# Attention with relative positions: two of four probability tiles transposed by VectorE and moved by DMA, and the first batch prepared by matmuls

### What is the reference?

```python
x = x + linear_attention_block(layernorm(x))   # first
x = x + experts(layernorm(x))                  # second: low-rank experts, 2 of 8
x = x + attention(layernorm(x))                # third, below
x = x + experts(layernorm(x))                  # fourth

def attention(x):          # 16 heads of 8, 512 positions
    Q, K, V = heads(x @ Wq.T + bq), heads(x @ Wk.T + bk), heads(x @ Wv.T + bv)
    rel_pos = arange(L)[None, :] - arange(L)[:, None] + 127   # gathered from 255 rows of 8
    scores = einsum('bhld,bhrd->bhlr', Q, K) / sqrt(8)
    scores = scores + einsum('bhld,lrd->bhlr', Q, relative_k[rel_pos])
    attn = softmax(scores, axis=-1)
    out = einsum('bhlr,bhrd->bhld', attn, V) + einsum('bhlr,lrd->bhld', attn, relative_v[rel_pos])
    return out.transpose(0, 2, 1, 3).reshape(B, L, D) @ Wo.T + bo
```

### What does the change do?

Two things are changed at once.

- Turning: TensorE transposes only tiles 0 and 1 of a step (8 pieces of 128x128, not 16), kept by ScalarE and VectorE (one each). Tiles 2 and 3 are transposed by VectorE within blocks of 32x32 into the tile TD, and 16 DMAs a step on SyncE's queue, each of 32 partitions with 1 KB, move the blocks between groups of partitions into PT, whose layout is changed to fit. TensorE waits for them ahead of the relative values. The two DMAs of a query copy for the next batch stand in the same queue, ahead of a step's 16. The reciprocals are taken for two tiles at once, and the order of the loop on TensorE, VectorE and ScalarE is changed.
- First batch: its queries no longer go through DRAM. GpSimd builds eight selection matrices, TensorE multiplies the queries by them, and VectorE masks the results from PSUM into QR. The third layer norm is interleaved with the end of the experts, batch by batch, and its first projections start when batch 0 alone is normalised. GpSimd makes the other three prepared tiles of batch 0.

```diff
-        PT = sb("PT", [P, SLOTS, NCHUNK, NROW, 2 * P])
+        PT = sb("PT", [P, SLOTS, 2, NROW, NROW, NCHUNK, QUAD])
+        TD = sb("TD", [P, 2, NROW, 2, NCHUNK, QUAD])
...
+        def selection(m):
+
+            return seen(PT[:, 2, 0, 0, 0, 0, 0:1], [[1, P]], offset=P * m)
...
-            for b in range(NB):
+            def query_out(b):
                 sp.wait_ge(S["proj_out"], len(PIECES) * b + 1)
-                if b:
-                    sp.wait_ge(S["qs_first"], 16 * MASKS)
-                    sp.wait_ge(S["qs_second"], 16 * MASKS)
-                    sp.wait_ge(S["qs_in"], 2 * 16 * MASKS * (b - 1)) if b > 1 else None
+                if b > 1:
+                    sp.wait_ge(S["qs_in"], 2 * 16 * MASKS * (b - 1))
                 sp.dma_start(q_all, QB[:, :]).then_inc(S["q_out"], 16)
-                sp.wait_ge(S["q_out"], 16 * (b + 1))
-                for m in range(MASKS):
-                    k, i = m // HPR, m % HPR
-                    if b:
-                        sp.wait_ge(S["qr"], HPR + MASKS * (b - 1) + m)
-                    to = XN[:, 0, :] if b else PROB[:, k, i, :]
-                    for u in range(2):
-                        head = HPR * (2 * k + u) + i
-                        sp.dma_start(to[PAIR * u:PAIR * (u + 1), :],
-                                     bass.AP(tensor=q_all.tensor, offset=head * HD * SEQ, ap=[[0, GQ], [SEQ, HD], [1, SEQ]]))\
-                            .then_inc(S["qs_in" if b else "qs_second" if k else "qs_first"], 16)
+
+            def query_copies(b, m):
+                k, i = m // HPR, m % HPR
+                if m == 0:
+                    sp.wait_ge(S["q_out"], 16 * b)
+                if b > 1 or m:
+                    sp.wait_ge(S["qr"], MASKS * (b - 1) + m)
+                for u in range(2):
+                    head = HPR * (2 * k + u) + i
+                    sp.dma_start(XN[PAIR * u:PAIR * (u + 1), 0, :],
+                                 bass.AP(tensor=q_all.tensor, offset=head * HD * SEQ, ap=[[0, GQ], [SEQ, HD], [1, SEQ]]))\
+                        .then_inc(S["qs_in"], 16)
+
+            def move(t):
+
+                p = t // 2
+                sp.wait_ge(S["spun"], 2 * (t + 1))
+                if p >= SLOTS:
+                    sp.wait_ge(S["ov"], ROUNDS * ((p - SLOTS) // 2 + 1))
+                for a in range(NROW):
+                    for g in range(NROW):
+                        sp.dma_start(PT[QUAD * a:QUAD * (a + 1), p % SLOTS, t % 2, g, 2:NROW, :, :], TD[QUAD * g:QUAD * (g + 1), t % 2, a, :, :, :])\
+                            .then_inc(S["moved_odd" if t % 2 else "moved_even"], 16)
+
+            for t in range(STEPS):
+                b, m = t // NSTEP + 1, t % NSTEP - FIRST_MASK + 1
+                if b < NB and m == -1:
+                    query_out(b)
+                if b < NB and 0 <= m < MASKS:
+                    query_copies(b, m)
+                move(t)
...
+            for m in range(MASKS):
+                pool.tensor_copy(selection(m), seen(ident[:, :], [[QUAD, 2], [0, GQ], [1, HD]], offset=PAIR * (m // HPR) + HD * (m % HPR)))\
+                    .then_inc(S["select"], 1)
...
+            pool.wait_ge(S["proj_out"], 1)
             for i in range(HPR):
-                place(0, 1, i)
+                m = pool.tensor_scalar(QKD[:, 0, :, i, :], QB[:, :].rearrange("p (t q) -> p t q", q=GQ), own_head[:, i:i + 1], None, ALU.mult)
+            m.then_inc(S["finished"], 1)
+            pool.wait_ge(S["proj_out"], 2)
+            pool.tensor_scalar(KC[:, 0, :], KF[:, 0, :], relk_last[:, 0:1], None, ALU.add).then_inc(S["finished"], 1)
+            pool.wait_ge(S["proj_out"], 3)
+            pool.tensor_tensor(VC[:, 0, :, :, :], VP[:, 0, FARC:NCHUNK, :, :], seen(relv_last[:, :], [[0, NCHUNK - FARC], [0, NH], [1, HD]]),
+                               ALU.add).then_inc(S["finished"], 1)
...
+            def mean(b):
+                pe.wait_ge(S["moe"], b + 1)
+                pe.matmul(bank(0, b), averager[:, :], X[:, b, :], start=True, stop=True).then_inc(S["mean"], 1)
+
+            def variance(b):
+                pe.wait_ge(S["sq"], 2 * NB + b + 1)
+                pe.matmul(bank(1, b), averager[:, :], SQ[:, b, :], start=True, stop=True).then_inc(S["var"], 1)
+
+            experts(0, 1, lambda b: mean(0) if b == 1 else mean(1) if b == 3 else None)
+            variance(0)
+            mean(2)
+            mean(3)
+            variance(1)
...
-                pe.wait_ge(S["pt_act"], 2 * (t + 1))
-                pe.wait_ge(S["pt_dve"], 2 * (t + 1))
+                pe.wait_ge(S["pt_act"], t + 1)
+                pe.wait_ge(S["pt_dve"], t + 1)
+                pe.wait_ge(S["moved_odd" if t % 2 else "moved_even"], 16 * MOVES * (h + 1))
...
+            def select(m):
+
+                if m == 0:
+                    pe.wait_ge(S["select"], MASKS)
+                    pe.wait_ge(S["dev"], 3 * NB)
+                    pe.wait_ge(S["proj_out"], 1)
+                elif m < NROW:
+                    pe.wait_ge(S["proj_out"], m)
+                else:
+                    pe.wait_ge(S["qr_dve"], m - NROW + 1)
+                pe.matmul(ps[:, (m + NROW - 1) % NROW, :], selection(m), QB[:, :], start=True, stop=True).then_inc(S["copied"], 1)
+
+            pe.wait_ge(S["xn"], NB + 1)
+            pe.wait_ge(S["dev"], 2 * NB + 3)
+            for to, kind in enumerate(PIECES):
+                project_piece(0, kind, to)
+            select(0)
+            variance(2)
+            select(1)
+            variance(3)
+            for m in range(2, MASKS):
+                select(m)
...
                     turn(n, 0)
                     turn(n, 1)
                 if phase == 1 and k >= 0:
+                    values(k, 0)
+                    gather(k, 0)
                     relative_values(4 * k + 2)
                     relative_values(4 * k + 3)
                 elif phase == 2 and k >= 0:
                     values(k, 1)
-                elif phase == 3 and k >= 0:
-                    values(k, 3)
+                    values(k, 2)
+                elif phase == 3:
+                    if n < STEPS:
+                        next_piece(n)
+                    if k >= 0:
+                        values(k, 3)
+                        gather(k, 1)
                 elif phase == 0:
                     if k >= 0:
                         output(k)
-                    if n < STEPS:
-                        next_piece(n)
-                if 1 <= n <= STEPS:
-                    turn(n, 2)
-                    turn(n, 3)
-                if phase == 1 and k >= 0:
-                    values(k, 0)
-                elif phase == 2 and k >= 0:
-                    values(k, 2)
-                elif phase == 3 and k >= 0:
-                    gather(k)
-                elif phase == 0 and 0 <= k + 1 < BLOCKS:
-                    relative_values(4 * k + 4)
-                    relative_values(4 * k + 5)
+                    if 0 <= k + 1 < BLOCKS:
+                        relative_values(4 * k + 4)
+                        relative_values(4 * k + 5)
...
-            def invert(n, r):
-                dve.wait_ge(S["prob"], NROW * n + r + 1)
-                dve.reciprocal(inv_sum[:, n % 2, r:r + 1], row_sum[:, n % 2, r:r + 1]).then_inc(S["inv"], 1)
+            def invert(n, pair):
+                dve.wait_ge(S["prob"], NROW * n + 2 * pair + 2)
+                both = slice(2 * pair, 2 * pair + 2)
+                dve.reciprocal(inv_sum[:, n % 2, both], row_sum[:, n % 2, both]).then_inc(S["inv"], 1)
 
             def keep(n, r):
 
                 t = n - 1
-                dve.wait_ge(S["tr"], NROW * t + r + 1)
-                dve.tensor_copy(PT[:, t // 2 % SLOTS, :, r, P * (t % 2):P * (t % 2 + 1)],
-                                ps[:, 2 * PAIRS[n % 3][2] + r % 2, :].rearrange("p (c q) -> p c q", c=NCHUNK)).then_inc(S["pt_dve"], 1)
+                dve.wait_ge(S["tr"], 2 * t + r + 1)
+                dve.tensor_copy(seen(PT[:, t // 2 % SLOTS, t % 2, 0, r, 0, 0:1], [[QUAD, NCHUNK], [NROW * NCHUNK * QUAD, NROW], [1, QUAD]]),
+                                ps[:, 2 * PAIRS[n % 3][2] + r, :].rearrange("p (c g q) -> p c g q", c=NCHUNK, g=NROW)).then_inc(S["pt_dve"], 1)
+
+            def spin(n, r):
+
+                t = n - 1
+                dve.wait_ge(S["norm"], NROW * t + r + 1)
+                if r == 2 and t > 1:
+                    dve.wait_ge(S["moved_odd" if t % 2 else "moved_even"], 16 * MOVES * (t // 2))
+                dve.transpose(seen(TD[:, t % 2, 0, r - 2, 0, 0:1], [[QUAD, NCHUNK], [2 * NCHUNK * QUAD, NROW], [1, QUAD]]),
+                              PROB[:, t % 2, r, :].rearrange("p (c a k) -> p c a k", c=NCHUNK, a=NROW)).then_inc(S["spun"], 1)
...
+            def mask(m):
+                dve.wait_ge(S["copied"], m + 1)
+                dve.tensor_tensor(QR[:, 0, m // HPR, :, m % HPR, :], ps[:, (m + NROW - 1) % NROW, :].rearrange("p (t q) -> p t q", q=GQ),
```

(169 more changed lines are left out.)

29 lines of the change are left out of this document (9 added, 20 removed).

### What did one profiled run look like?

How to read it: one execution, slowest core, us unless ns; L and a number is a source line. 1 busy time by engine, 2 the same in 40 slices (tenths; PEclk the granted TensorE clock), 3 DMA queues, 4 the chain that set the end, 5 groups by cost and what they waited for, 6 DMA issues and landing times.

```text
span 702.9 us, 22652 instructions
## 1 busy us (share of the span) xinstructions
PE 584.4 (83%) x9932; PEld 361.7 (51%) x9932; DVE 460.4 (65%) x1009; ACT 351.6 (50%) x802; POOL 364.4 (52%) x356
## 2 busy tenths in 40 slices
PE   3623969757168999999999999999999999999746
PEld 1201424343045665667666567666566676656615
DVE  1699853455347876676867657787767777766363
ACT  1952573404036555465665556656546566545240
POOL 4591450020066668565676765667756566555130
PEclk9976999969569999999999999999999999999986
DMA  6032000000400011100101100001110000000001
GB/s 170 0 60 122 1 4 0 0 1 15 119 1 17 18 48 32 33 3 4 33 19 46 32 19 3 7 29 35 45 33 3 4 3 3 4 2 3 3 1 60
DMA packets 7506, 18.17 MB, mean 26 GB/s; under 512 B 1146, under 2 KB 1208, under 8 KB 7152
## 3 DMA queue, kind: packets, MB, share of 16 engines
q1 hardware_dynamic: 6960, 16.54, 7.6%
q0 software_dynamic: 448, 0.17, 0.6%
HBM read 14.58 MB, written 2.16 MB: 24 GB/s over the span
## 4 chain that ended last, share of the span: by engine, by line
PE 75%; DVE 13%; ACT 4%; issue 3%; DMA 3%; SPq 1%; POOL 1%; DVEq 0%; POOLq 0%
PE ps L528 17%; PE ps L513 13%; PE ps L484 10%; PE ps L569 9%; PE ps L552 7%; PE ps L383 2%; PE ps L578 2%; PE ps L585 2%; PE ps L386 2%; PE ps L415 2%; DVE XN L776 2%; PE ps L445 2%; PE ps L450 1%; PE ps L446 1%; DVE QVK L788 1%
## 5 line engine op out<-in xcount | busy, mean ns | idle before, releaser
L363 POOL TENSOR_TENSOR PROB<-PROB,inv_sum 128x512 f32<-128x512 f32 x256 | 262.0, 1040 | 164.5 <-DVE inv_sum L964 164.5
L734 ACT ACTIVATE PROB<-ps,neg_max 128x512 f32<-128x512 f32 x256 | 174.4, 684 | 115.0 <-DVE neg_max L960 115.0
L960 DVE TENSOR_REDUCE neg_max<-ps 128x1 f32<-128x512 f32 x256 | 172.7, 678 | 14.6 <-PE ps L513 13.2
L970 DVE COPY PT<-ps 128x512 f32<-128x512 f32 x128 | 88.5, 691 | 91.0 <-PE ps L528 89.0
L528 PE MATMUL ps<-ident,PROB 128*128 128x128 f32 x1024 | 140.8, 280 | 3.8 <-DVE PT L970 1.7
L528 PEld LDWEIGHTS ps<-ident,PROB 128*128 128x128 f32 x1024 | 111.4, 141 | 57.3 <-POOL PROB L363 31.0
L741 ACT ACTIVATE PT<-ps 128x512 f32<-128x512 f32 x128 | 76.0, 594 | 106.0 <-PE ps L528 104.9
L513 PE MATMUL ps<-RK,QR 64*32 64x512 f32 (+11 forms) x2048 | 99.6, 491 | 16.5 <-POOL QR L353 16.5
L513 PEld LDWEIGHTS ps<-RK,QR 64*32 64x32 f32 x2048 | 32.0, 107 | 74.5 <-issue 70.6
L552 PE MATMUL ps<-PT,RV 128*32 128x64 f32 x3328 | 54.9, 220 | 7.8 <-issue 5.2
L964 DVE RECIPROCAL inv_sum<-row_sum 128x1 f32<-128x1 f32 x256 | 40.2, 157 | 29.3 <-ACT PROB L734 29.3
(11 more groups left out here) (163 smaller groups left out, 608.3 us busy)
## 6 DMA issues: line engine op xcount, KB each, us to landing
XN<-q_all SPq DMA_DIRECT2D x48, 128.0 KB
RV<-relv_all SPq DMA_DIRECT2D x1, 2560.0 KB, 13.1
PROB<-q_all SPq DMA_DIRECT2D x16, 128.0 KB
WL<-weights_in SPq DMA_DIRECT2D x1, 1060.0 KB, 10.5
X<-x_in SPq DMA_DIRECT2D x4, 256.0 KB, 4.2
q_all<-QB SPq DMA_DIRECT2D x4, 256.0 KB, 2.2
out<-X SPq DMA_DIRECT2D x4, 256.0 KB, 2.5
W<-weights_in SPq DMA_DIRECT2D x1, 708.5 KB, 13.3
```

The source lines that it names most:

```text
L363: pool.tensor_tensor(prob, prob, inv_sum[:, n % 2, r:r + 1].to_broadcast([P, SEQ]), ALU.mult).then_inc(S["norm"], 1)
L734: act.activation(PROB[:, n % 2, r, :], ps[:, bank_of(n, r), :], ACT.Exp, bias=neg_max[:, n % 2, r:r + 1], accum_out=row_sum[:, n % 2, r:r ...
L960: dve.tensor_reduce(neg_max[:, n % 2, r:r + 1], ps[:, bank_of(n, r), :], AX_X, ALU.max, negate=True).then_inc(S["max"], 1)
L970: dve.tensor_copy(PT[:, t // 2 % SLOTS, :, r, P * (t % 2):P * (t % 2 + 1)], ps[:, 2 * PAIRS[n % 3][2] + r % 2, :].rearrange("p (c q) -> p ...
```

### How long did it take before?

| what | value |
|---|---|
| time, median of 3 runs | 700.3 us (697.37 to 702.49) |
| the profiled execution's own time | 704.61 us |
| its span in the trace | 702.9 us |
| PE (TensorE matmul) busy | 584.4 us, 83% |
| DVE (VectorE) busy | 460.4 us, 65% |
| ACT (ScalarE) busy | 351.6 us, 50% |
| POOL (GpSimd) busy | 364.4 us, 52% |
| DMA queue of SyncE | 6960 packets, 16.54 MB, 7.6% of 16 engines' span |
| chain that ended last | PE 75%, DVE 13%, ACT 4%, issue 3%, DMA 3% |

### What was expected?

The prediction took TensorE to bound the loop before the change and SyncE's DMA queue after it, at about 7.0 us a step. Sum: 700 - 20 (start) + 13 (longer loop) = 693 us, range 648 to 750.

### Faster or slower?

The kernel now needs 39.0% more time.

The changed kernel takes 973.5 us (median of 4 runs, 970.7 to 976.4) against 700.9 us before: the ratio is 1.390 (95% interval 1.383 to 1.397). It is slower by 273 us. The forecast was 693 us with a range of 648 to 750.

A forecast was written before the change was run, and what follows sets the result against it.

The forecast's parts named there:

- 70 us of transposes: Attention loop, TensorE: eight transposes of 1.09 us taken out of each of 64 steps, leaving about 5.9 us a step.
- VectorE's block transpose: Attention loop, VectorE: two block transposes replace one 0.69 us copy, each costing about as much; 5.2 us a step becomes 5.6.
- The start: Before the first relative scores: selection matmuls and masks take about 8 us, not 24, and the norm runs ahead; 20 us off.
- 0.41 us for one move: SyncE's queue in the loop: each plain 32-partition copy was taken to issue in 0.41 us, 6.6 us a step for 16.
- the forecast's own sum for the queue: SyncE's queue: 6.6 us a step of moves plus 51 issues for later batches, 31 us in all; about 7.0 us a step.
- the strongest way to the other side: SyncE's queue: if a move costs the query copies' 0.61 us, 9.8 us a step and near 840 us; no chance given.
- The 13 us by which the loop was to grow: Attention loop: with the queue as limit and TensorE waiting for moves, it ends about 13 us longer; the 70 us go uncollected.
- 1 us in each four steps: TensorE after a pair's second step is turned: one transfer's landing and part of an issue train show, some 1 us.

### Why was the prediction wrong?

**The main cause.** The attention loop's length is set by SyncE's queue, which issues 16 small DMAs a step, to move transposed blocks between partitions, one after another at a mean of 0.687 us (with the query copies among them): 1075 issues took 739 us of a span of 969 us, and the queue waited for its data for 1.5 us of them. With the same bytes in 8 DMAs a step the kernel took 688.3 us, in 4 a step 615.0 us, and with the same 16 DMAs a step but 4 of them issued by ScalarE 829.2 us, against 973.5 us. (With 8 or 4 a step the blocks land in wrong partitions; these two show what issues cost and are no versions to use.) What the three have in common is fewer issues on that one queue; the bytes, and the places where the program waits, were the same in all of them.

**What was right.** The forecast said that the queue, not TensorE, would become the limit of the loop, and that TensorE would wait for the moves after the second step of a pair; both happened. It took 70 us of transposes out of TensorE's work and put TensorE at about 5.9 us a step: with 4 moves a step the loop took 6.0 us a step. That run, 615.0 us, against 678.5 us for the kernel before with only the first batch's new preparation added, puts the worth of the turned part at 63 us if its DMAs were almost free. VectorE's block transpose was taken to cost about what a copy does, 0.69 us, and took 0.70 us:

```profile
L1082 DVE STREAM_TRANSPOSE TD<-PROB x128: 696/702/712, 182.9 to 906.4; 128x512 f32<-128x512 f32 x128
```

**The start: right in its size, partly by luck.** The forecast took 20 us off: some 16 because matmuls and masks replace the round trip through DRAM (24 us down to 8), the rest because the layer norm runs ahead. With this new preparation alone the kernel was 20.8 us faster, and the first relative scores began 21.4 us earlier. The row in which batch 0's queries are written splits this, before and after:

```profile
173.02 0.75 DVE L930 TENSOR_SCALAR QB<-ps,bias_q 128x512 f32<-128x512 f32 x1 [1.75 <-PE ps L463]
...
163.69 0.75 DVE L1031 TENSOR_SCALAR QB<-ps,bias_q 128x512 f32<-128x512 f32 x1 [1.22 <-PE ps L508]
```

From there to the first relative scores 24.2 us passed before (to 197.97) and 12.1 us after (to 176.58). So the new preparation gave 12 us and the earlier norm 9 us; one part was taken 4 us too large and the other 5 us too small.

**The step that failed: 0.41 us for one move.** The forecast reasoned that plain copies of 32 partitions would issue faster than the query copies' 0.61 us, since the profile before showed 0.34 us for one store and 0.45 us each for four loads. Measured, a move held the queue for 0.59 us in the median, the next began 0.63 us after it, and with all that is in the queue the mean was 0.687 us. The store's 0.34 us was a single issue on a queue that had been resting; the same store, issued in the changed kernel between moves, took 0.53 us. The loads are another matter: at the start of the changed kernel they took 0.45 us each again, four in a row, so not every issue in a train costs 0.6 us, and what sets the difference was not tried. The train that resembled the moves in its price was that of the 16 query copies, 0.61 us each, and the forecast had set it aside as another kind of copy. Among the moves shape and size did not matter: 32 KB, 64 KB and 128 KB took 0.59, 0.60 and 0.60 us in the median. At 0.61 us the forecast's own sum for the queue comes to 10.2 us a step, 9.8 for the moves and 0.5 for the query copies, against the 7.0 that it used. The forecast named this case as the strongest way to the other side and left it outside its range.

**That case was also priced too low.** It was put near 840 us. By the same sum, 0.20 us more for each of 1024 moves is 205 us more than 693, about 898 us. (The 13 us by which the loop was to grow are also a little less than the forecast's own terms give: 16 groups of steps at 1 us each are 16 alone.) The rest up to 973 lies in the queue as well: it needed 11.5 us a step and not 10.2. 1075 issues at 0.61 us would be 656 us; they took 739. A move follows the last at 0.63 us, and 63 of the 1024 take 1.0 to 1.8 us, 50 us in all above the median; that brings the mean to 0.687 us with all that is in the queue. What makes an issue long was not tried; it stays open.

**How the wait spreads.** A queue that falls behind holds more than the one matmul that reads its data. TensorE waited 206.9 us for the landings, and VectorE 180.7 us for the moves to free the tile that it transposes into; behind these two ScalarE waited 503.0 us for row maxima:

```profile
ACT PROB L816 <- DVE neg_max L1062: 503.0, 137, 15.9
POOL PROB L395 <- DVE inv_sum L1067: 287.4, 92, 13.2
PEld ps L598 <- issue: 280.6, 50, 12.0
PE ps L598 <- DMA PT<-TD: 206.9, 32, 11.9
DVE TD L1082 <- DMA PT<-TD: 180.7, 42, 7.0
```

The longest of these, ScalarE's 503.0 us, is a symptom; the chain that ended last names the queue. So is TensorE's clock: granted at 0.79 between 400 and 500 us with its gaps, and at 1.00 in the same stretch with 4 moves a step, where the gaps are gone. The same 9564 recorded matmuls kept TensorE busy for 605.7 us in the changed kernel and for 520.6 us with 4 moves a step.

**Enough issues removed is not all.** With 8 moves a step (688.3 us) the queue had 54 us of waits left within the loop and so was not always the limit, but the time was still 73 us above that with 4. TensorE waited 54.7 us, up to 4.7 us at a time, for the last moves of a pair, against 8.8 us with 4; most of the remainder is TensorE's busy time, 546.5 us against 520.6, at a mean granted clock of 0.91 against 0.95. A train of eight issues takes about 5 us and lands 2 us later, and it starts only when the last block of the step is transposed. The forecast allowed 1 us in each four steps for this; with 8 moves it measured 3.4 us each time (54.7 / 16), and in the changed kernel TensorE waited twice in each four steps, 6.5 us each time (206.9 / 32). In the changed kernel this is the same lateness of the queue seen from TensorE and no further term of the sum.

**Issuing and landing.** From issue to landing a move took 1.9 us in the median. The Trainium skill, on its page "DMA: Bandwidth & Descriptors" (Anatomy of one DMA, told there for GpSimd's path), puts the fixed cost of a DMA at about 2.0 us, most of it the receipt of the write. The trace agrees with the total on SyncE's queue; no run here shows what part of it is the receipt. The Trainium skill gives in the same section about 50 ns of that to the sequencer's dispatch; the trace of this case, on SyncE's queue, shows 0.59 us for which a DMA holds the issuer, and the measurement decides. With a quarter of the moves issued by ScalarE instead the time fell from 973.5 to 829.2 us. The Trainium skill, on its page "Trainium Kernel Development and Optimization" (Key Constraints), says that issuing from several engines saves the sequencer's issue time alone, since the DMA engines are shared; the trace agrees, and here that issue time was the bound.

### What carries over to other kernels?

Count the DMAs that a loop puts on one queue and multiply by the issue interval of a train of issues in the trace, not by the time of a lone one; for the moves of this kernel that is 0.63 us and more, with 32 KB as with 128, so by these figures a step of 6 us has room for eight or nine with nothing to spare, and fewer if what they carry is wanted soon. Here the blocks had to hop between four groups of partitions, with a DMA for every pair of groups, and this number, not its bytes, was the price. When one term of a sum decides between gain and loss, price it by the worst row that resembles it before choosing the likeliest case.

### What did the runs show of the hardware?

- The time that one DMA holds the issuing queue did not depend on its size: 0.59, 0.60 and 0.60 us in the median for 32, 64 and 128 KB between two tiles in SBUF, and 0.63 us for query copies of 128 KB out of DRAM (the same copies took 0.57 us in the kernel before). Four loads of 256 KB in a row at the start of the kernel began only 0.45 us apart, before and after. From ScalarE's queue a 32 KB move took 0.61 us.
- An issue on a resting queue was shorter: a store of 256 KB took 0.32 to 0.34 us after a rest of 40 us or more, and 0.53 to 0.58 us right behind other issues. The four output stores of 256 KB, each 0.5 us behind the end of the last, took 0.33 to 0.34 us. With 4 moves a step the first move of a step, issued after a pause of 0.4 us or more in every step, took 0.47 us in the median and the other three 0.60.
- Some issues in a train take 1.0 to 2.0 us. In the changed kernel 63 of the 1024 moves do, and the mean of a move's issue is 0.64 us against a median of 0.59 (654 us over 1024).
- VectorE transposes a 128x512 float32 tile in blocks of 32x32 in 0.70 us, about as long as its copy of such a tile from PSUM (0.66 to 0.69 us).
